# Splitting the fp32 to bf16 cast of a layer norm between VectorE and ScalarE

### What is the reference?

```python
def _layernorm(x, axis=-1, eps=1e-5):
    m = jnp.mean(x, axis=axis, keepdims=True)
    v = jnp.var(x, axis=axis, keepdims=True)
    return (x - m) / jnp.sqrt(v + eps)

x = L0_attn_a_x                                   # (8, 2048, 1024) fp32
x = x + attn_a(_layernorm(x), Wk, Wv, Wo, gate, freqs)   # cumulative sums with phasors
x = x + ffn(_layernorm(x), weight)                       # x @ sign(weight).T
x = x + attn_b(_layernorm(x), Wq, bq, ..., Wo, bo)       # causal softmax, 16 heads of 64
x = x + ffn(_layernorm(x), weight)
```

### What does the change do?

In each layer norm the casts of the odd blocks are issued on ScalarE, as an activation with the function Copy, in place of VectorE's `tensor_copy`. Waits and regions are the same; the squares and all else stay where they are.

```diff
-                tk = b.op("vector", lambda v, cb=cb: v.tensor_copy(
-                    LNT[:, cb * T:(cb + 1) * T], XT[:, cb * T:(cb + 1) * T]),
-                    wait=w + [tok_tprev], sem=None, inc=0)
+                if cb % 2 == 0:
+                    tk = b.op("vector", lambda v, cb=cb: v.tensor_copy(
+                        LNT[:, cb * T:(cb + 1) * T],
+                        XT[:, cb * T:(cb + 1) * T]),
+                        wait=w + [tok_tprev], sem=None, inc=0)
+                else:
+                    tk = b.op("scalar", lambda s, cb=cb: s.activation(
+                        LNT[:, cb * T:(cb + 1) * T],
+                        XT[:, cb * T:(cb + 1) * T], AF.Copy),
+                        wait=w + [tok_tprev], sem=None, inc=0)
                 copy_toks.append(tk)
```

### What did one profiled run look like?

One profiled execution on the slowest core, in us unless ns is written; L12 is line 12 of the kernel. 1 busy time (PEld: TensorE's weight loads), 2 busy tenths in 40 slices (PEclk: granted clock), 3 DMA queues, 4 the chain that ended last, 5 costly groups with the idle time before them and its releaser, 6 DMA issues.

```text
span 1678.6 us, 16303 instructions; the slowest of 8 cores (1661.0 to 1678.6 us)
## 1 busy us (share of the span) xinstructions
PE 1004.4 (60%) x5088; PEld 426.5 (25%) x5088; DVE 855.1 (51%) x1088; ACT 610.4 (36%) x731; POOL 56.9 (3%) x69
## 2 busy tenths in 40 slices
PE   0435343431320961962687878878788888777458
PEld 0112111110100420420333343434343434233123
DVE  0667888888989356456532222232323232235653
ACT  0435333443221022022055464646464646721300
POOL 1000000000000100000100000000000000010000
PEclk9867667676655975976888887878887888789679
DMA  9003213311001300100402010100110100022025
GB/s 252 0 1 38 19 19 38 37 13 13 0 0 13 31 8 1 40 11 0 38 1 20 1 17 3 11 9 7 13 18 3 15 5 1 1 26 26 0 76 176
DMA packets 73155, 42.03 MB, mean 25 GB/s; under 512 B 67696, under 2 KB 67696, under 8 KB 71024
## 3 DMA queue, kind: packets, MB, share of 16 engines
q0 software_dynamic: 66592, 16.78, 11.0%
q1 hardware_dynamic: 6480, 24.21, 4.5%
HBM read 47.28 MB, written 10.49 MB: 34 GB/s over the span
## 4 chain that ended last, share of the span: by engine, by line
PE 47%; DVE 31%; ACT 9%; DMA 6%; issue 5%; DVEq 1%; SPq 1%; POOL 1%; ACTq 0%; POOLq 0%
PE PC L648 7%; PE PC L717 5%; PE PRB L792 5%; PE POB L893 4%; PE PRB L815 4%; PE PRB L838 4%; PE POB L897 4%; DVE LNT L402 3%; DVE POOLBF L397 3%; DVE LNT L259 2%; PE PD L521 2%; PE PC L916 2%; DVE POOLBF L591 2%; DVE POOLBF L573 2%; DVE POOLBF L566 2%
## 5 line engine op out<-in xcount | busy, mean ns | idle before, releaser
L961 ACT ACTIVATE POOLBF<-PC 128x1024 bf16<-128x1024 f32 x128 | 131.0, 1023 | 155.6 <-PE PC L921 76.8
L853 DVE CAST POOLBF<-PRB 128x128 bf16<-128x128 f32 x128 | 37.7, 294 | 178.8 <-PE PRB L844 177.3
L893 PE MATMUL POB<-POOLBF 128*65 128x512 bf16 (+1 forms) x320 | 120.8, 382 | 0.8 <-DVE PF L1017 0.8
L897 PE MATMUL POB<-POOLBF 128*65 128x512 bf16 (+1 forms) x320 | 115.3, 375 | 0.0
L266 ACT ACTIVATE POOLBF<-LNT 128x2048 bf16<-128x2048 bf16 x16 | 30.6, 1910 | 230.8 <-DVE LNT L259 230.5
L961 ACT ACTIVATE POOLBF<-PD 128x1024 bf16<-128x1024 f32 x96 | 98.3, 1023 | 14.7 <-PE POB L897 0.9
L521 PE MATMUL PD<-LNT,WSB 128*128 128x512 bf16 x128 | 38.4, 468 | 97.0 <-ACT POOLBF L529 97.0
L307 PE MATMUL POB<-LNT,ONESB 128*1 128x512 bf16 x128 | 41.0, 478 | 86.6 <-DVE LNT L259 86.6
L648 PE MATMUL PC<-BIG,WSA 128*128 128x512 bf16 x256 | 59.8, 394 | 45.3 <-DVE BIG L603 40.1
L1000 PE MATMUL POB<-PF,ONESRB 1*64 1x512 bf16 x64 | 28.6, 447 | 85.2 <-DVE PF L996 53.7
L727 DVE TENSOR_TENSOR XT<-XT,PC 128x512 f32<-128x512 f32 x64 | 44.0, 687 | 66.4 <-PE PC L717 65.3
(11 more groups left out here) (156 smaller groups left out, 2078.3 us busy)
## 6 DMA issues: line engine op xcount, KB each, us to landing
XT<-xT SPq DMA_DIRECT2D x8, 1024.0 KB, 17.8
yT<-XT SPq DMA_DIRECT2D x8, 1024.0 KB, 5.0
BIG<-wts POOLq DMA_DIRECT2D x8, 256.0 KB, 7.0
wsgn<-BIG SPq DMA_DIRECT2D x8, 256.0 KB, 2.5
WSA<-wsgn SPq DMA_DIRECT2D x8, 256.0 KB, 2.9
WSB<-wsgn SPq DMA_DIRECT2D x8, 256.0 KB, 3.7
WSA<-wk POOLq DMA_DIRECT2D x4, 256.0 KB, 4.6
WSA<-wv POOLq DMA_DIRECT2D x4, 256.0 KB, 7.4
```

The costliest lines, as they stand in the source:

```text
L893: t.matmul(PO0[0:65, o:o + N], VSB[:, kt * 130:kt * 130 + 65], ep[:, 0:N], start=(kt == 0), stop=(kt == nkt - 1))
L897: return t.matmul(PO1[0:65, o:o + N], VSB[:, kt * 130 + 65:kt * 130 + 130], ep[:, 512:512 + N], start=(kt == 0), stop=(kt == nkt - 1))
L961: return s.activation(ep[:, 0:1024], ps[:, 0:1024], AF.Exp)
```

### What were the times without the change?

| | before |
|---|---|
| time, two runs | 1691.37 and 1745.61 us (median 1718.49) |
| time of the profiled execution | 1680.36 us |
| its span, slowest core (all cores 1661.0 to 1678.6) | 1678.6 us |
| TensorE matmuls, busy | 1004.4 us (60%) |
| VectorE, busy | 855.1 us (51%) |
| ScalarE, busy | 610.4 us (36%) |
| casts `LNT<-XT` on VectorE, 32 of them | 1226/1227/1228 ns (min/median/max) |
| idle of ScalarE before the squares of line 266 | 230.8 us, 230.5 of it ended by a cast |
| mean granted clock of the slowest core | 0.783 |

### What was predicted before the run?

At each norm's entry TensorE was taken to wait for casts and squares. Savings of 5.1 + 3 x 1.2 = 8.7 us of 1680, set against the two quicker earlier times, gave 1681 us, range 1664 to 1712.

### Faster or slower?

The kernel now needs 0.54% less time.

The changed kernel takes 1670.37 us (median) against 1678.91 us for the kernel before: the ratio is 0.9946 with a 95% interval of 0.9926 to 0.9966, so 9.1 us less (5.7 to 12.4). It is a little faster, well within 2%.

The account below looks back on a forecast made before the run.

Parts of the forecast that it names:

- The first norm: Entry of the first norm: ScalarE casts four blocks before VectorE begins; sums of squares start near 50.6, 5.1 us earlier.
- The later norms: Entries of the three later norms: ScalarE becomes what ends last; sums of squares start 1.2 us earlier in each.
- VectorE's own share: Entry of the fourth norm: with four casts taken off VectorE, its casts and squares end near 1554.
- The clock: Behind the plain sums: TensorE idles some 4.6 us, clock rises later, 48 matmuls at 0.43 us cost 10 us a norm; about 1705 us.
- Nothing behind the norms changes: Stages after the layer norms: claimed unchanged, so the whole saving of 8.7 us comes from the norms.
- The sum: Savings of all four norms together: 5.1 + 3 x 1.2 = 8.7 us of 1680, half a per cent.
- The level: Whole kernel: 1681 us, placed near the two quicker times of before less the sum.

### Why was the prediction right?

The main cause of the measured 9.1 us (interval 5.7 to 12.4) is ScalarE's head start in the first norm, worth 5.1 us. There VectorE stands behind three small instructions that wait for the constants until 38.4 us, while the input landed earlier: ScalarE casts its four blocks from 19.9 to 36.8 us, and the first apply comes at 63.2 us in place of 68.3 (mean of the cores). When ScalarE's casts were made to wait for the constants too, the sums of squares of that norm started at 55.8 us, against 50.0 in the changed kernel and 55.2 before, and nothing of its gain was left.

- **The first norm, forecast 5.1 us because ScalarE casts while VectorE still waits for the constants: right.** The sums of squares start 5.3 us earlier on the mean, the first apply 5.1. With the split in the first norm alone the lower quartile of the spans of all cores, a steadier measure than the slowest core, fell by 7.1 us (5.1 to 9.2); with it in the other three alone, by 3.4 (2.3 to 6.1).
- **The later norms, forecast as a swap in which ScalarE becomes what ends last and 1.2 us each are saved: the mechanism was right, and the size somewhat too large.** ScalarE ends last there: four casts and four squares of 1.91 us with 0.15 us between them. With one cast of each later norm given back to VectorE the sums of squares started another 2.1 us earlier, while the plain sums moved by only 0.3 to 0.7. At the start of the sums of squares the change saves 0.8, 1.4 and 1.1 us, at the first apply only 0.4, 1.4 and 0.6. So the three norms gave 2.3 us and not 3.6. The mis-sized term is that a saving at the sums of squares would pass through whole; the next point says why it does not. VectorE's own share ended 11.9 us after the start of the last addition in the fourth norm and not 11 us as forecast, which changed nothing, since ScalarE ended at 16.3.
- **The clock, which the longer idle time of TensorE behind the plain sums would make rise later, priced at up to 10 us a norm as the way to a slower kernel: 0.4 to 0.6 us in two norms.** TensorE idles 5.1 us there in the fourth norm, forecast 4.6, before 2.0. From the sums of squares to the matmul that broadcasts their result it took 11.4 and 11.3 us before in the second and fourth norm, and 11.8 and 11.9 after; in the third it was 11.3 before and 11.35 after. The windows of the fourth norm show the granted clock, here for the kernel before, whose sums of squares start at 1560.66 (PEclk is the granted clock: 0.50 is 1.2 GHz, 1.00 is 2.4 GHz):

```profile
core 2: us, PE busy (x) PEld busy (x) DVE busy (x) ACT busy (x) POOL busy (x), PEclk, DMA share, GB/s
...
1562.00:1564.00 2.00, 2.00 (x11) 0.62 (x10) 0.00 (x0) 0.00 (x0) 0.00 (x0) 0.50 0.00 0
1564.00:1566.00 2.00, 2.00 (x12) 0.79 (x11) 0.68 (x1) 0.79 (x2) 0.00 (x0) 0.96 0.00 0
```

and for the changed kernel, whose sums of squares start at 1546.37:

```profile
1541.00:1542.00 1.00, 0.27 (x2) 0.00 (x0) 0.76 (x1) 1.00 (x1) 0.00 (x0) 1.00 0.00 0
...
1543.00:1544.00 1.00, 0.00 (x0) 0.00 (x0) 0.00 (x0) 1.00 (x1) 0.00 (x0) 1.00 0.00 0
1544.00:1546.00 2.00, 0.00 (x0) 0.00 (x0) 0.00 (x0) 1.85 (x2) 0.00 (x0) 0.55 0.00 0
...
1548.00:1550.00 2.00, 2.00 (x10) 0.71 (x9) 0.00 (x0) 0.00 (x0) 0.00 (x0) 0.50 0.00 0
1550.00:1552.00 2.00, 2.00 (x8) 0.71 (x7) 0.68 (x1) 1.09 (x2) 0.00 (x0) 0.74 0.00 0
```

  Before, the clock is 0.96 on the mean of the stretch from 3.3 to 5.3 us behind the start of the sums of squares; after, it is 0.74 from 3.6 to 5.6 us behind it. If it rose once in each stretch, that is at about 3.5 us before and 4.7 after, an estimate from these two rows; at half the clock, 1.2 us cost 0.6, which is what the fourth norm lost. In the changed kernel the clock rose when the plain sums were nearly over, at 1541, stood at 2.4 GHz while TensorE had nothing to do, and was back at 1.2 GHz before the squares came at 1546.37; the rise was spent on idle time, and the next one came later. In the third norm, where nothing was lost, the changed kernel had no such early rise: the clock stood at 0.50 from 733 to 748 us and at 0.77 from 748 to 750, with the squares from 745.27 on. That the idle time moves the rise is read from these rows and was not tried by itself. The rise does come, within 5 us, so the 48 matmuls behind the first slice ran mostly at full speed, where that scenario had them all at half.
- **"Nothing behind the norms changes": nearly.** The feed-forward stage behind the second norm is 0.7 us shorter, the same on all cores, because two short gaps of VectorE are gone from it (last section). The second attention stage is 5.6 us shorter in the one profile of the changed kernel, which is within its scatter over cores; the split in the later norms alone lowered the quartile of the core spans by 3.4 us, of which the norms and the feed-forward stage make 3.0, so at most little of the 5.6 is real.
- **The time, forecast 1681 us, measured 1670.4.** The sum (8.7 us forecast, 9.1 timed) was right in its larger term, and that it agrees so closely is in part luck: the norms made 7.5 us of it, too little in the later ones, and 0.7 came from gaps that nobody had forecast. The level was off, since it was taken from two runs and a profile (1680 to 1746 us), of which the two quicker less the sum make 1677 and not 1681, and 38 runs have a median of 1678.9.

What stays open: the timed ratios of the four variants (the split in the first norm alone, in the later norms alone, three casts instead of four, and ScalarE waiting for the constants) have intervals too wide to divide the 9.1 us by themselves. The division rests on the stage times of one profile each and on the quartile of the core spans.

### What carries over to other kernels?

When half of an engine's work goes to another engine, count the whole queue that the receiver then has: here ScalarE's cast is 1.6 times as dear, and four casts before four squares made ScalarE the new last, so that 5.6 us taken off VectorE in a norm brought the sums of squares 0.8 to 1.4 us forward and the norm's result 0.4 to 1.4. Ask instead which engine can start while the other is held by something that has nothing to do with the work: that was worth 5.1 us, once. And split by duration, not by count: three casts in place of four brought the sums of squares 2.1 us further forward in each later norm. Whether that reaches the time that counts is another matter: with three casts the quartile of the core spans fell by 13.9 us, and the slowest core's time by 0.6% only, hardly more than with four (0.5%), because some cores ran long in every execution.

### What did the runs show of the hardware?

**Cores lengthen in pairs, and the slowest core is the metric.** In the 32 compared executions of the kernel before in the session of the experiments, 67 of 256 core spans lie more than 14 us above the lower quartile, and on the mean 20 us above the others. Cores 0 and 1, 2 and 3, 4 and 5, 6 and 7 do it together: the two agree in 125 of 128 cases (36 of 36 with three casts on ScalarE). One such pair sets the time of the whole execution. At least one core was long in 14 of 36 executions of the changed kernel (on another chip; both of a pair in 9 of them), in 22 of 32 of the kernel before (21), and in 9 of 9 with three casts (9). Two stretches of the attention stage with three casts, on core 0 and then on core 4 (columns as in the windows above; the granted clock is the third number from the end):

```profile
1160.00:1260.00 100.00, 76.08 (x438) 33.62 (x437) 29.66 (x51) 48.56 (x62) 2.63 (x3) 0.80 0.17 15
1260.00:1360.00 100.00, 82.26 (x465) 35.67 (x466) 29.51 (x52) 52.67 (x65) 2.63 (x3) 0.81 0.10 9
```

```profile
1160.00:1260.00 100.00, 81.28 (x478) 36.58 (x482) 31.22 (x54) 54.41 (x68) 2.63 (x3) 0.86 0.09 9
1260.00:1360.00 100.00, 82.51 (x484) 36.54 (x488) 30.38 (x54) 57.09 (x69) 2.63 (x3) 0.85 0.09 9
```

The long core gets a granted clock of 0.80 and 0.81 where the other gets 0.86 and 0.85, and does fewer matmuls in the same time. The cores are not at the same point of their work in these stretches, so this shows that the clock goes with the length, not why a pair loses it. Whether a kernel's timing makes it likelier (9 of 9 against 22 of 32) is open, and so is why the changed kernel's share on its chip is lower.

**Short gaps that no wait explains.** VectorE has a gap of 0.46 us between two instructions of the same chain where all their neighbours have 0.10 (kernel before, behind the second norm):

```profile
640.72 0.43 DVE L397 TENSOR_TENSOR POOLBF<-LNT,POOLBF 128x512 bf16<-128x512 bf16 x1 [0.46 <-DVE LNT L402]
...
679.20 0.42 DVE L402 TENSOR_TENSOR LNT<-POOLBF 128x512 bf16<-128x512 bf16 x1 [0.46 <-DVE POOLBF L397]
```

Both are gone from this stretch in the changed kernel, and 2 x 0.36 us are the 0.7 us by which its feed-forward stage is shorter. One of the gaps of the third norm has moved too, from the squares (where it held up the sums) to a later place, which is 0.4 of the 1.4 us that this norm gained. ScalarE has one too: before its fourth cast in the second norm of the changed kernel it idles 0.43 us where 0.15 is usual, which is 0.3 of what that norm's sums of squares fall short of the others; with the split in the later norms alone it is not there. The view puts this gap down to a cast of VectorE, for which the kernel does not wait at this place. The gaps stand at the same instruction on every core, and stand elsewhere in the variants with another number of instructions ahead of them. What they are was not tried.
